# Head normalisation of a quantised attention: variances of four heads in one bank, one root for four, spread back by a bfloat16 matmul

## What was changed

The second self head stage and both cross head stages call a new function, `head_rows_by_four`; the first self stage keeps `head_rows`. In the new function the variance of head 4j+r is a matmul with 32 output columns that lands on partitions 32r to 32r+31 of one bank, so one bank holds four heads, and Ln and Exp run once for four heads. The root is then cut into three bfloat16 parts (on partitions 0, 1 and 2 and up of each quarter), and a bfloat16 matmul with a 0/1 matrix adds the three parts of one head and spreads them to all 128 partitions. The projected head is copied out of its bank at once (by VectorE; in the self stage every fourth head by ScalarE), and VectorE later multiplies the copy by the spread root, eight heads behind the projection. In all stages `evacuate` now writes bfloat16 directly and the clip works on bfloat16 in place, the wait of `evacuate` moves, and `Grids` keeps one buffer of grids in place of two. One line of `prepare` builds the spreading matrix.

```diff
@@ -1577,6 +1577,8 @@
         self.p_col = mem.sbuf("qa_p_col", [P, 1])
         self.place = mem.sbuf("qa_place", [P, 3 * DC * H * P], BF16)
         self.center = mem.sbuf("qa_center", [P, P])
+        self.part_of = mem.sbuf("qa_part_of", [P, 6])
+        self.spread_of = mem.sbuf("qa_spread_of", [P, 4, P], BF16)
         self.prepared = mem.sem("qa_prepared")
 
         self.self_part = stack.enter_context(ExitStack())
@@ -1626,6 +1628,7 @@
         for s in range(4):
             steps.do(v.tensor_scalar(self.w_col[:, s, :], self.in_scale[:, s, :], self.w_scale[:, s:s + 1], None, ALU.mult))
         steps.do(v.reciprocal(self.in_recip[:], self.in_scale[:]))
+        steps.do(v.tensor_copy(self.spread_of[:], self.part_of[:, 2:6].unsqueeze(2).to_broadcast([P, 4, P])))
         steps.do(v.reciprocal(self.smooth[:], self.smooth[:]))
         steps.do(v.tensor_tensor(self.p_col[:], self.w_scale[:, 4:5], self.w_scale[:, 5:6], ALU.mult))
         for at in (0, 2):
@@ -2109,9 +2112,11 @@
 
         s, n = self.jobs[j]
         v, half = self.nc.vector, slice(n * HALF, (n + 1) * HALF)
-        low, grid = self.low[:, j % 2], self.grid[:, j % 2]
+        low, grid = self.low[:, j % 2], self.grid[:]
         if piece == 0:
             dve.wait_ge(self.low_made, DC * (j + 1))
+            if j >= 1:
+                dve.wait_ge(self.rounded, j)
             steps = Steps(dve, self.steps)
             steps.count = self.stepped
             fp8_grid(self.nc, steps, low, grid)
@@ -2208,6 +2213,124 @@
             for i in range(values.count):
                 dve.wait_ge(projected, count + i + 1)
                 nc.vector.tensor_copy(values.dst(i), g.bank[(count + i) % 4][:]).then_inc(scaled, 1)
+
+        @block.gpsimd
+        def _(pool):
+            for i in range(count):
+                pool.wait_ge(scaled, i + 1)
+                nc.gpsimd.tensor_scalar(dst(i), dst(i), 1.0, g.head_ln[:, 1, column(i):column(i) + 1], ALU.mult, ALU.add).then_inc(biased, 1)
+                if beside is not None:
+                    beside.subtract_step(pool, nc.gpsimd, i)
+
+
+def head_rows_by_four(nc, g, mem, name, count, project, dst, column, values, quant, act_copies=(), beside=None):
+
+
+    SQ, LAG, GROUP4, W = 6, 8, 4, 32
+    sq = mem.sbuf(name + "_sq", [P, SQ, HALF])
+    rstd = mem.sbuf(name + "_rstd", [P, HALF])
+    high = mem.sbuf(name + "_high", [P, HALF], BF16)
+    parts = mem.sbuf(name + "_parts", [P, 2, HALF], BF16)
+    projected, squared, act_copied, dve_copied = (mem.sem(name + s) for s in ("_projected", "_squared", "_act_copied", "_dve_copied"))
+    var_done, logged, rooted, high_done, rest_done, mid_done, split_done = (
+        mem.sem(name + s) for s in ("_var", "_logged", "_rooted", "_high_done", "_rest_done", "_mid_done", "_split_done"))
+    spread, scaled, biased = mem.sem(name + "_spread"), mem.sem(name + "_scaled"), mem.sem(name + "_biased")
+    groups, total = count // GROUP4, count + values.count
+    last_step = max(total, count + LAG)
+
+    def on_act(i):
+        return i < count and i % GROUP4 in act_copies
+
+    def copied(i):
+
+        return (act_copied if on_act(i) else dve_copied), sum(on_act(k) == on_act(i) for k in range(i + 1))
+
+    def group_at(i, lag):
+
+        j, r = divmod(i - lag, GROUP4)
+        return j if r == 0 and 0 <= j < groups else None
+
+    with nc.Block() as block:
+        @block.tensor
+        def _(pe):
+            for i in range(last_step):
+                if i < total:
+                    if i >= 4:
+                        pe.wait_ge(*copied(i - 4))
+                    (project(i, g.bank[i % 4]) if i < count else values(i - count, g.bank[i % 4])).then_inc(projected, 1)
+                j = group_at(i, 4)
+                if j is not None:
+                    pe.wait_ge(squared, GROUP4 * (j + 1))
+                    if j >= 2:
+                        pe.wait_ge(logged, j - 1)
+                    for r in range(GROUP4):
+                        last = nc.tensor.matmul(g.bank[4 + j % 2][r * W:(r + 1) * W, :], g.head_mean_w[:, 0:W],
+                                                sq[:, (GROUP4 * j + r) % SQ, :], start=True, stop=True)
+                    last.then_inc(var_done, 1)
+                if LAG <= i < count + LAG:
+                    h = i - LAG
+                    pe.wait_ge(split_done, h // GROUP4 + 1)
+                    if h >= 2:
+                        pe.wait_ge(scaled, h - 1)
+                    nc.tensor.matmul(g.bank[6 + h % 2], quant.spread_of[:, h % GROUP4, :], parts[:, h // GROUP4 % 2, :],
+                                     start=True, stop=True).then_inc(spread, 1)
+
+        @block.scalar
+        def _(act):
+            nc.scalar.preload_act_table_set(LN_EXP_TABLE)
+            for i in range(count + GROUP4):
+                if i < count:
+                    act.wait_ge(projected, i + 1)
+                    if i >= SQ:
+                        act.wait_ge(var_done, (i - SQ) // GROUP4 + 1)
+                    nc.scalar.activation(sq[:, i % SQ, :], g.bank[i % 4][:], ACT.Square).then_inc(squared, 1)
+                    if on_act(i):
+                        nc.scalar.copy(dst(i), g.bank[i % 4][:]).then_inc(act_copied, 1)
+                j = group_at(i, 5)
+                if j is not None:
+                    act.wait_ge(var_done, j + 1)
+                    if j >= 1:
+                        act.wait_ge(split_done, j)
+                    nc.scalar.activation(rstd[:], g.bank[4 + j % 2][:], ACT.Ln, bias=g.eps[:, 0:1]).then_inc(logged, 1)
+                    act.wait_ge(logged, j + 1)
+                    nc.scalar.activation(rstd[:], rstd[:], ACT.Exp, scale=-0.5).then_inc(rooted, 1)
+                    act.wait_ge(rooted, j + 1)
+                    nc.scalar.copy(high[:], rstd[:]).then_inc(high_done, 1)
+                j = group_at(i, 6)
+                if j is not None:
+                    act.wait_ge(rest_done, j + 1)
+                    nc.scalar.copy(high[:], rstd[:]).then_inc(mid_done, 1)
+                if beside is not None and i >= LAG + 2:
+                    beside.scalar_step(act, i - LAG - 2)
+
+        @block.vector
+        def _(dve):
+            v = nc.vector
+            for i in range(last_step):
+                if i < total and not on_act(i):
+                    if i < count:
+                        dve.wait_ge(squared, i + 1)
+                    else:
+                        dve.wait_ge(projected, i + 1)
+                    v.tensor_copy(dst(i) if i < count else values.dst(i - count), g.bank[i % 4][:]).then_inc(dve_copied, 1)
+                j = group_at(i, 5)
+                if j is not None:
+                    dve.wait_ge(high_done, j + 1)
+                    v.scalar_tensor_tensor(out=rstd[:], in0=high[:], scalar=quant.part_of[:, 0:1], in1=rstd[:],
+                                           op0=ALU.mult, op1=ALU.add).then_inc(rest_done, 1)
+                j = group_at(i, 6)
+                if j is not None:
+                    dve.wait_ge(mid_done, j + 1)
+                    if j >= 2:
+                        dve.wait_ge(spread, GROUP4 * (j - 1))
+                    v.scalar_tensor_tensor(out=parts[:, j % 2, :], in0=high[:], scalar=quant.part_of[:, 1:2], in1=rstd[:],
+                                           op0=ALU.mult, op1=ALU.add).then_inc(split_done, 1)
+                if LAG <= i < count + LAG:
+                    h = i - LAG
+                    dve.wait_ge(spread, h + 1)
+                    dve.wait_ge(*copied(h))
+                    v.scalar_tensor_tensor(out=dst(h), in0=dst(h), scalar=g.head_ln[:, 0, column(h):column(h) + 1],
+                                           in1=g.bank[6 + h % 2], op0=ALU.mult, op1=ALU.mult).then_inc(scaled, 1)
 
         @block.gpsimd
         def _(pool):
@@ -2323,6 +2446,8 @@
                 if i >= 4 and (i - 3) % tiles_per_out == 0:
                     j = (i - 3) // tiles_per_out - 1
                     act.wait_ge(out_ready, (j + 1) * tiles_per_out)
+                    if j >= 2:
+                        act.wait_ge(finished, j - 1)
                     evacuate(act, j, out_bank(j)).then_inc(out_read, 1)
 
         @block.gpsimd
@@ -2369,7 +2494,6 @@
 
             def quantized_out(mem, catq, first_head, name):
 
-                rows = mem.sbuf(f"qa_{name}_rows", [P, 2, HALF])
                 low2 = mem.sbuf(f"qa_{name}_low", [P, 2, HALF], BF16)
                 grid2 = mem.sbuf(f"qa_{name}_grid", [P, 2, HALF], BF16)
                 shifted = mem.sbuf(f"qa_{name}_shifted", [P, HALF])
@@ -2377,16 +2501,14 @@
 
                 def evacuate(act, j, bank):
                     b, gr = divmod(j, G)
-                    if j >= 2:
-                        act.wait_ge(clipped, 2 * j - 3)
                     for r in range(2):
                         h = first_head + 2 * gr + r
-                        last = nc.scalar.mul(rows[:, j % 2, r * S:(r + 1) * S], bank[:, r * S:(r + 1) * S],
```

(27 more changed lines are left out.)

## The program it belongs to

```python
def _ln(x, w, b):
    mu = jnp.mean(x, axis=-1, keepdims=True)
    var = jnp.mean(jnp.square(x - mu), axis=-1, keepdims=True)
    return (x - mu) * jax.lax.rsqrt(var + EPS) * w + b

def _div_clamp_fp8(x, scale):
    y = jnp.clip(x.astype(jnp.float32) / scale, -FP8_MAX, FP8_MAX)
    y = y.astype(jnp.bfloat16).astype(jnp.float32)
    return _fp8_roundtrip(y)
...
# q, k = _ln(heads of the fp8 projections of x); qx, kx = _ln(heads of projections of x and of a context)
# self and cross attention over them (softmax(q k / sqrt(128)) v), then the outputs are divided by a
# smoothing vector, rounded by _div_clamp_fp8 and projected back to 256 features
```

## The kernel as it stood

| | before |
|---|---|
| median of 3 runs, us | 2220.1 |
| the profiled execution's own time, us | 2216.51 |
| its span, us | 2214.7 |
| mean granted TensorE clock (share of full speed) | 0.942 |
| TensorE matmul (PE) busy, us (share) | 1920.3 (87%) |
| VectorE (DVE) busy, us (share) | 1116.8 (50%) |
| ScalarE (ACT) busy, us (share) | 1023.0 (46%) |
| GpSimd (POOL) busy, us (share) | 648.0 (29%) |

### Profiler output for the unedited kernel

The page is one execution under the profiler, slowest core; times in us unless marked ns, Lnnn a source line. Parts: engine busy times, 40 slices in busy tenths (PEclk is TensorE's granted clock), DMA queues, the critical chain, the costliest instruction groups (busy, mean ns, idle before and its releaser), DMA issues. The chain is left out here.

```text
span 2214.7 us, 27921 instructions
## 1 busy us (share of the span) xinstructions
PE 1920.3 (87%) x9785; PEld 1108.4 (50%) x9804; DVE 1116.8 (50%) x2174; ACT 1023.0 (46%) x2145; POOL 648.0 (29%) x700
## 2 busy tenths in 40 slices
PE   2996578989968999999999999999899999557976
PEld 0442336746423664675457744477454666323443
DVE  4758226925437772782256622466310231366847
ACT  1764124613338556665736637366321121133756
POOL 4414127502508242243302222022131070243101
PEclk9998888988989999999999999999998999677998
DMA  9620231011010000101000000000114231235200
GB/s 160 111 78 22 80 114 33 13 67 82 0 38 1 1 1 1 58 1 57 1 1 1 1 0 0 1 1 1 61 59 170 105 144 50 65 114 165 67 1 20
DMA packets 46150, 107.76 MB, mean 49 GB/s; under 512 B 9484, under 2 KB 28697, under 8 KB 40854
## 3 DMA queue, kind: packets, MB, share of 16 engines
q1 hardware_dynamic: 42940, 97.11, 14.7%
q0 software_dynamic: 3072, 8.87, 1.3%
HBM read 75.30 MB, written 21.07 MB: 44 GB/s over the span
## 5 line engine op out<-in xcount | busy, mean ns | idle before, releaser
L2582 PEld LDWEIGHTS bank<-qa_cross_probs_t,qa_vx 128*128 128x128 f32 x1024 | 123.9, 191 | 85.0 <-ACT qa_cross_probs_t L2322 85.0
L2314 ACT ACTIVATE qa_cross_probs<-bank,qa_cross_neg_max 128x512 f32<-128x512 f32 x128 | 88.1, 688 | 157.0 <-DVE qa_cross_neg_max L2283 156.9
L2582 PE MATMUL bank<-qa_cross_probs_t,qa_vx 128*128 128x128 f32 x1024 | 145.6, 285 | 4.8 <-ACT qa_cross_probs_t L2322 4.8
L2576 PE MATMUL bank<-qa_kx,qa_qx 128*128 128x512 f32 x256 | 130.5, 594 | 3.2 <-PEq L49 3.2
L2283 DVE TENSOR_REDUCE qa_cross_neg_max<-bank 128x1 f32<-128x512 f32 x128 | 88.5, 692 | 88.3 <-PE bank L2576 88.3
L2401 POOL TENSOR_TENSOR qa_cross_shifted<-qa_cross_low,qa_cross_grid 128x512 f32<-128x512 bf16 x32 | 36.9, 1154 | 278.6 <-DVE qa_cross_grid L2394 278.6
L397 DVE TENSOR_REDUCE ca_neg_max<-bank 128x2 f32<-128x1024 f32 x64 | 77.6, 1222 | 40.3 <-PE bank L321 40.2
L2021 ACT ACTIVATE f_hid<-bank,f_b 128x320 f32<-128x320 f32 x64 | 33.7, 527 | 131.5 <-PE bank L1971 131.5
L397 DVE TENSOR_REDUCE ia_neg_max<-bank 128x2 f32<-128x1024 f32 x64 | 77.5, 1222 | 26.2 <-PE bank L321 26.1
L1982 PE MATMUL bank<-f_w,f_hid 128*128 128x256 f32 (+1 forms) x384 | 88.9, 384 | 0.5 <-ACT f_hid L2021 0.5
L2314 ACT ACTIVATE qa_self_probs<-bank,qa_self_neg_max 128x256 f32<-128x256 f32 x128 | 59.5, 471 | 59.7 <-DVE qa_self_neg_max L2283 59.7
(11 more groups left out here) (531 smaller groups left out, 4495.9 us busy)
## 6 DMA issues: line engine op xcount, KB each, us to landing
f_w<-in_f_w SPq DMA_DIRECT2D x21, 1024.0 KB, 7.2
ca_k<-ca_k_parts SPq DMA_DIRECT2D x48, 128.0 KB, 5.4
ia_k<-k_scratch SPq DMA_DIRECT2D x8, 768.0 KB, 5.9
f_w<-in_f_w SPq DMA_DIRECT2D x1, 3840.0 KB, 18.4
ca_q<-ca_q_parts SPq DMA_DIRECT2D x48, 64.0 KB, 5.3
key_windows<-la_rows SPq DMA_DIRECT2D x12, 256.0 KB, 3.7
k_scratch<-ia_k_parts SPq DMA_DIRECT2D x4, 768.0 KB, 3.7
ia_q<-q_scratch SPq DMA_DIRECT2D x8, 384.0 KB, 6.8
```

What stands on the lines that cost most here:

```text
L2314: nc.scalar.activation(probs[:, i % 3, cols], score_bank(i)[:, cols], ACT.Exp, bias=neg_max[:, i % 4, s:s + 1], accum_out=sums[:, i % 4, s ...
L2576: return nc.tensor.matmul(bank[:], qx[:, h, b * S + qt * P:b * S + (qt + 1) * P], kx[:, h // 2, b * SK:(b + 1) * SK], start=True, stop=True)
L2582: last = nc.tensor.matmul(bank[:, kk * P:(kk + 1) * P], vx[:, b * KC + c, h // 2 * HD:(h // 2 + 1) * HD], probs_t[:, c, :], start=(c == 0) ...
```

## Expected

The prediction took TensorE to bound the changed head stages: 9 us less from 24 self heads and 24 from 64 cross heads, less 7 of charges, plus perhaps 1 from the clip, about 27 us less, 2193 us, range 2183 to 2208.

## On the chip

Change in run time: -0.92%.

The changed kernel takes 2199.6 us (median of 4 runs, 2195.4 to 2202.9) against 2220.5 before: 0.9908 of the time, 95% interval 0.9891 to 0.9925, or 17 to 24 us less. Its profiled execution took 2201.07 us with a span of 2199.4, 15.3 less than the span before; single executions of one kernel differ by a few us.

What follows compares the result with a forecast made beforehand.

Steps and rivals of the forecast that it cites:

- TensorE bounds the head stages: In the changed head stages TensorE sets the period, 2.15 us a self head and 2.58 a cross head; ScalarE and VectorE have slack.
- A narrow group of 512 columns takes 1.0 to 1.1 us: In the head stages, four narrow float32 variance matmuls overlap, taking 1.0 to 1.1 us for 512 columns.
- The rival in which the narrow matmuls run one after another: In the head stages, no overlap: 88 spread matmuls (19 us) add to unchanged variance time, 2240 us; chance of slower 0.08.
- The period falls to 1.78 us (self) and 2.2 us (cross): In the head stages, TensorE saves 0.38 us a head; VectorE's 1.65 (self) and 1.8 us (cross) fit under it.
- The 24 self heads: In the second self head stage, 24 heads at 0.37 us less each give 9 us.
- 4 us for the end of the self stage: Charge of 4 us: VectorE exceeds TensorE in eight value tiles, and the last scale and bias trail the stage's end.
- the forecast of 1.8: In the self stage's eight value tiles, VectorE's work takes 1.8 us against 1.5, so it does not fit.
- 3 us for the weight split in the first cross stage: Charge of 3 us: the output weight split on GpSimd and ScalarE meets a shorter period in the first cross stage.
- About 1 us from the lighter clip: In the attention stages, the lighter clip perhaps saves 1 us more.

## Looking back

### Why the prediction was right in direction and somewhat too high in size

The main cause of the gain is that four variance matmuls with 32 output columns run side by side in TensorE, which bounded the head stages. Four of them take 1.06 us; with the four put back to 128 columns and all else as changed they took 3.60 us, and the kernel 2243.4 us against 2218.9 for the kernel before. Without the overlap the change would be a loss.

Point by point:

- **TensorE bounds the head stages** (before the change a self head takes 2.15 us and a cross head 2.58, all of it matmuls): right. Putting 2.5 us of matmul back into each group of four heads lengthened the group by 2.33 us, while ScalarE's and VectorE's work was the same.
- **A narrow group of 512 columns takes 1.0 to 1.1 us**, taken from one of 256 columns that took 0.64: right, 1.06. The Trainium skill, "TensorEngine Tiling (Array Packing)", section "Theoretical Speedup", gives up to 4 times for a dimension of at most 32; this case's traces have 3.60 / 1.06 = 3.4. The rival in which the narrow matmuls run one after another (2240 us) did not happen, and the kernel with full-width matmuls (2243.4 us) shows how near its price was.
- **The period falls to 1.78 us (self) and 2.2 us (cross), as VectorE's 1.65 and 1.8 us of work a head fit under it**: this step failed. Measured were 8.40 / 4 = 2.10 and 9.24 / 4 = 2.31 us. The work does fit, but it was summed and not put in order. VectorE, which runs its list in order, stood idle for 1.20 us a group until ScalarE had done Ln, Exp and a cast of the group's root, with the scaling of an earlier head behind that wait; TensorE's next spread (the bfloat16 matmul that hands a head its root) needed that scaling and waited 1.09 us in the self stage and 0.25 in the cross stages. With that one VectorE step moved behind the scaling, and not one instruction fewer, the periods were 7.25 / 4 = 1.81 and 8.83 / 4 = 2.21 us, close to the forecast ones; the three stages took 9.2 us less, and the kernel 2192.9 us in place of 2199.6. The 24 self heads, forecast at 9 us less, gave 5.1, and 9.8 with the step moved; the 32 heads of the second cross stage, forecast at 12, gave 9.0, and 11.4 with the step moved.
- **4 us for the end of the self stage** (VectorE over TensorE in the value tiles, the last scaling and bias behind): about the right size, 3.3 us, and 3.9 with the step moved, but half of its reason did not happen, so the size is in part luck. The last scaling and bias do trail: the attention's first matmul waited 2.81 us in place of 1.50. But in the changed kernel TensorE waited for VectorE at none of the eight value tiles; VectorE had 0.69 + 0.73 = 1.42 us a tile there, as the combinations (the steps that cut a group's root into bfloat16 parts, which the forecast of 1.8 has in it) come only with the last group, against TensorE's 1.51. The rest of the cost is work of TensorE that now falls among the value tiles, the last group's variances and the spreads of the last eight heads.
- **3 us for the weight split in the first cross stage**: too small, it cost 5.2. The first cross stage was 1.0 us longer than the second before the change and 6.2 after it. GpSimd needs two subtractions and a bias, 1.16 + 1.16 + 0.69 = 3.0 us, a step, over the period of 2.58 us before and further over the 2.31 after. It held up ScalarE, that the root, that VectorE, and TensorE stood for 3.48 us and then went at half its clock. With the split's ScalarE steps thinned to every second head the stage took 5.8 us less, about the length of the second cross stage, and the kernel 2195.8 us.
- **About 1 us from the lighter clip**: too small. The side changes alone (the old head function everywhere, the bfloat16 clip and the moved wait kept) shortened the two self attentions by 3.4 us and the kernel by 2 to 7. In the changed kernel the self attentions gave 2.4.

Together, forecast 27 us: self heads 5, cross heads 21, clip 1. The traces show 1.8, 12.8 and 2.4, so 17.0. Of the 10 us between, the order of VectorE's list accounts for 9.2 and the split, beyond the 3 charged, for some 2, while the clip gave 1.4 more than forecast. The medians of the runs show 20.9, with 17 to 24 in the interval. The start of the first head stage alone, which lies ahead of all changed head stages, moved by 5.3 us among the profiled executions, so the two figures don't contradict each other.

### What to carry to other kernels

A sum over partitions that is made by a matmul with a constant matrix leaves the same result on every output partition, so few output columns are enough: put four such matmuls on different quarters of the output partitions, share what follows among them, and spread the result back by one cheap bfloat16 matmul. When work moves to an engine that has room, do not only add up its busy time: lay its list out in order and ask, at each wait for a long chain (here Ln, Exp, cast), what stands behind it that another engine needs, and put that first. When a stage gets a shorter period, everything that was paced beside it per step (here a weight split on GpSimd) has to be paced anew.

### What the runs showed of the hardware

- Four float32 matmuls of 128*32 with 512 columns take 1.06 us as recorded, though one record of them is as long (605 ns) as one of a full matmul (592 ns). The spread behind them starts 0.99 us after the first of them (1325.23 to 1326.22), against 0.86 for one full matmul. So overlapping four costs some 0.13 us over the ideal.
- After TensorE had stood for 3.48 us its granted clock was 0.50 of full speed (1.2 GHz) in the 5 us that followed, and one projection took 3.62 us instead of 1.88. The 1.09 us waits, once a group, left the clock at 1.00.
- VectorE's combination of two tiles in SBUF took 1.50 us instead of 0.75 when it began while a GpSimd subtraction was under way (1061.83 to 1062.99). The Trainium skill, "SBUF — State Buffer", section "Summary: rules for kernel authors", says that of a VectorE instruction with two SBUF inputs and a GpSimd one that reads SBUF the second to issue waits for the first; the trace agrees within 0.2 us: had it waited to the subtraction's end and then taken its 0.75 us, it would have ended at 1063.74, and it ended at 1063.54. It lay on the path to TensorE's 3.48 us wait, so it can account for up to 0.75 us of it; with the split thinned no such combination took over 1.04 us.
